# Bias rows written into PSUM by ScalarE in place of a product with a matrix of ones

**Trace summary.** How to read it: one execution, slowest core, us unless ns; L and a number is a source line. 1 busy time by engine, 2 the same in 40 slices (tenths; PEclk the granted TensorE clock), 3 DMA queues, 4 the chain that set the end, 5 groups by cost and what they waited for, 6 DMA issues and landing times. The chain is left out here.

```text
span 2278.4 us, 28514 instructions
## 1 busy us (share of the span) xinstructions
PE 1710.0 (75%) x8954; PEld 1208.7 (53%) x8954; DVE 1477.0 (65%) x3179; ACT 779.1 (34%) x1608; POOL 1294.6 (57%) x1359
## 2 busy tenths in 40 slices
PE   4878888788858888865777667677578887777774
PEld 3556556555547777755667534444366554333332
DVE  4566676666756556567887645555467777676775
ACT  1233233323335445433444422223255554111111
POOL 7767767767336666601111266666366666777555
PEclk9898899989979889877888879888799999999997
DMA  4222232222212222213333322222123232233331
GB/s 113 64 76 71 72 78 77 77 69 77 61 40 61 60 63 68 61 44 95 117 115 98 98 59 77 80 75 81 52 84 99 87 90 86 88 104 98 97 95 43
DMA packets 131466, 179.26 MB, mean 79 GB/s; under 512 B 37525, under 2 KB 54692, under 8 KB 131190
## 3 DMA queue, kind: packets, MB, share of 16 engines
q1 hardware_dynamic: 82886, 135.50, 19.6%
q0 software_dynamic: 37632, 22.27, 5.0%
q10 hardware_dynamic: 10800, 19.67, 2.4%
HBM read 140.74 MB, written 52.91 MB: 85 GB/s over the span
## 5 line engine op out<-in xcount | busy, mean ns | idle before, releaser
L454 POOL DMA_INDIRECT S<-dtab,qcol x588 | 595.8, 1013 | 168.5 <-issue 158.0
L806 PE MATMUL bank<-EB,relw 128*128 128x512 f32 x400 | 215.5, 690 | 49.7 <-DVE EB L1433 49.7
L454 POOL DMA_INDIRECT S<-in_x,srcc x196 | 208.6, 1064 | 59.7 <-issue 59.7
L1170 DVE TENSOR_REDUCE asmall<-NT 128x8 f32<-128x512 f32 x300 | 196.6, 679 | 66.6 <-ACT NT L849 65.7
L454 POOL DMA_INDIRECT D<-in_x,dstc x196 | 199.3, 1017 | 65.0 <-issue 64.6
L514 POOL DMA_INDIRECT out<-S,outc x196 | 202.7, 1034 | 56.0 <-issue 52.6
L441 POOL TENSOR_TENSOR token<-token 1x1 f32<-1x1 f32 x125 | 36.6, 293 | 341.4 <-DMA S<-dtab,qcol 153.4
L587 PEld LDWEIGHTS bank<-folded,NT 128*128 128x128 f32 x1600 | 221.3, 200 | 9.0
L587 PE MATMUL bank<-folded,NT 128*128 128x128 f32 x1600 | 220.8, 283 | 0.0
L594 PE MATMUL bank<-w,S 128*128 128x128 f32 x300 | 67.4, 365 | 181.3 <-DMA S<-dtab,qcol 142.1
L1244 DVE TENSOR_TENSOR_SCAN EB<-stream,carry,EB 64x512 f32<-64x512 f32 x150 | 192.2, 1282 | 12.5 <-POOL EB L498 8.9
(11 more groups left out here) (216 smaller groups left out, 3488.6 us busy)
## 6 DMA issues: line engine op xcount, KB each, us to landing
NT<-in_xT SPq DMA_DIRECT2D x100, 256.0 KB, 3.2
out<-NT SPq DMA_DIRECT2D x100, 256.0 KB, 2.1
stream<-keep_flat SPq DMA_DIRECT2D x150, 128.0 KB
dtab<-EB ACTq DMA_DIRECT2D x50, 256.0 KB, 3.0
stream<-low_flat SPq DMA_DIRECT2D x50, 256.0 KB, 3.5
w<-high_flat SPq DMA_DIRECT2D x50, 256.0 KB, 3.9
S<-dtab,qcol POOLq DMA_INDIRECT x588
near<-src_flat SPq DMA_DIRECT2D x50, 150.0 KB
```

The costliest lines, as they stand in the source:

```text
L454: pool.indirect_dma_start(chunk_rows(dest, c, s), None, source, bass.IndirectOffsetOnAxis(ap=index[:, c * TPC + s:c * TPC + s + 1], axis=0 ...
L806: mm = pe.matmul(bank[5 + h][:, :], relw[:, i, g, :, :].rearrange("p k m -> p (k m)"), low_x[i][h], start=i == 0, stop=i == 1)
L1170: dve.tensor_reduce(asmall[:, layer, 0, :], rows64(node_sq[layer]), AX.X, ALU.add).then_inc(signal(f"a_ss{layer}", i), 1)
```

**Old kernel.**

| what | before |
|---|---|
| profiled execution, time | 2280.22 us |
| its span | 2278.4 us |
| PE busy | 1710.0 us (75%) |
| DVE busy | 1477.0 us (65%) |
| ACT busy | 779.1 us (34%) |
| POOL busy | 1294.6 us (57%) |
| granted TensorE clock, mean | 0.885 |

**Reference program.**

```python
def _L0_gnn_ref(x, edge_index, edge_attr, W_src, b_src, W_tgt, b_tgt, ...):
    x_source = x @ W_src.T + b_src
    x_target = x @ W_tgt.T + b_tgt
    ...
    e = jax.nn.relu(e)
    msg = e[:, None] * x_source[src]
    return jax.ops.segment_sum(msg, tgt, num_segments=x.shape[0]) + x_target

def _L1_gnn_ref(feature, src, dst, W_out, b_out, attn_w, res_W, res_b):
    ...
    h = jax.ops.segment_sum(a[:, None] * z[src], dst, num_segments=n)
    return h + (feature @ res_W + res_b)
...
x = _layernorm(x + _L0_gnn_ref(...), axis=-1)
x = _layernorm(x + _L1_gnn_ref(...), axis=-1)
x = _layernorm(x + _L2_gnn_ref(...), axis=-1)
x = _layernorm(x + _L3_gnn_ref(...), axis=-1)
return x
```

**Change tried.** ScalarE copies the bias row, broadcast over the eight groups, from SBUF into the PSUM bank, and all products of the tile add to what stands there. In node steps and in stages l0 and l1b this replaces the product of ones, 300 in all. Five products prime the banks ahead of the stages concerned. In l1b the S tile alternates between banks 4 and 5, and l2 moves from banks 0 and 1 to banks 2 and 3. The splitting of the bias into bf16 parts on VectorE goes.

```diff
         fcol = sb("fcol", [P, 3])
-        ones_b = sb("ones_b", [P, P], BF16)
         one = sb("one", [1, 1])
         epsc = sb("epsc", [P, 2])
-        brow = sb("brow", [P, 3, CW], BF16)
+        bias_row = sb("bias_row", [P, 3, F])
         NT = sb("NT", [P, 13, CW])
...
             return bass.ds(c * TPC, TPC)
+
+        def bias_rows(i):
+
+            return bias_row[:, i:i + 1, :].broadcast_to([P, 8, F])
...
 
             def tile_product(dest, terms, bias):
 
-                if bias is not None:
-                    pe.matmul(dest[:, :], ones_b[:, :], brow[:, bias, :], start=True, stop=True)
+
                 for j in range(4):
                     for n, (rows, weight) in enumerate(terms):
                         mm = pe.matmul(quarter(dest, j), quarter(rows, j), weight,
-                                       start=bias is None and n == 0, stop=True, skip_group_check=True)
+                                       start=not bias and n == 0, stop=True, skip_group_check=True)
                 return mm
 
             def turn(dest, rows):
...
                 if block(i - 3):
                     pe.wait_ge(*done("a_r", i - 3))
-                    tile_product(bank[3], [(node_r, cen)], None).then_inc(signal("a_c2", i - 3), 1)
+                    tile_product(bank[3], [(node_r, cen)], False).then_inc(signal("a_c2", i - 3), 1)
                 if block(i):
                     pe.wait_ge(*done("a_in", i))
-                    pe.wait_ge(*done("a_x1", i - 1))
-                    tile_product(bank[0], [(node_in[i % 2], M0)], 0).then_inc(signal("a_c0", i), 1)
+                    pe.wait_ge(*done("a_b0", i))
+                    tile_product(bank[0], [(node_in[i % 2], M0)], True).then_inc(signal("a_c0", i), 1)
 
             def node_second(i):
...
                 if block(i - 1):
                     pe.wait_ge(*done("a_x1T", i - 1))
-                    pe.wait_ge(*done("a_x2", i - 2))
-                    tile_product(bank[1], [(node_x1T, M1)], 1).then_inc(signal("a_c1", i - 1), 1)
+                    pe.wait_ge(*done("a_b1", i - 1))
+                    tile_product(bank[1], [(node_x1T, M1)], True).then_inc(signal("a_c1", i - 1), 1)
                 if block(i - 2):
                     pe.wait_ge(*done("a_x2T", i - 2))
...
 
             pe.wait_ge(sem("fold_used"), 7)
-            pe.wait_ge(sem("brow"), 3)
             pe.wait_ge(sem("table"), 1)
             pe.wait_ge(sem("base"), 6)
             pe.wait_ge(sem("src_runs"), 1)
+            pe.wait_ge(sem("bias_rows"), 1)
+
+            def prime(banks):
+
+                for i in banks:
+                    mm = pe.matmul(bank[i][:, :], eye, w[:, 0:4, :].rearrange("p n m -> p (n m)"), start=True, stop=True)
+                mm.then_inc(sem("primed"), 1)
+
+            prime((0, 1))
 
             def look(c, g):
...
                     pe.wait_ge(*done("l0_scan", b))
-                    tile_product(bank[7], [(D[:, cs(b)], M0), (agg, cen)], 0).then_inc(signal("l0_cD", b), 1)
+                    pe.wait_ge(*done("l0_biasD", b))
+                    tile_product(bank[7], [(D[:, cs(b)], M0), (agg, cen)], True).then_inc(signal("l0_cD", b), 1)
                 if chunk(f):
...
                 if chunk(m):
-                    pe.wait_ge(*done("l0_eg", m))
-                    tile_product(bank[6], [(xsT[m % 2], M0)], 0).then_inc(signal("l0_cS", m), 1)
+                    pe.wait_ge(*done("l0_biasS", m))
+                    tile_product(bank[6], [(xsT[m % 2], M0)], True).then_inc(signal("l0_cS", m), 1)
                 if chunk(b):
...
 
 
+            pe.wait_ge(sem("l1_dve"), 1)
+            pe.wait_ge(*done("l1a_sc", CH - 1))
+            prime((4, 5, 6))
             for t in range(CH + 1):
                 if chunk(t):
-                    pe.wait_ge(*done("l1b_S", t - 1))
-                    tile_product(bank[5], [(S[:, cs(t)], M1)], 1).then_inc(signal("l1b_cS", t), 1)
+                    pe.wait_ge(*done("l1b_biasS", t))
+                    tile_product(bank[4 + t % 2], [(S[:, cs(t)], M1)], True).then_inc(signal("l1b_cS", t), 1)
                 for i in nodes("l1b", t, CH + 1):
                     node_step(i)
...
                     pe.wait_ge(*done("l1b_scan", t))
-                    pe.wait_ge(*done("l1b_D", t - 1))
-                    tile_product(bank[6], [(D[:, cs(t)], M1), (agg2[t % 2], WOC)], 2).then_inc(signal("l1b_cD", t), 1)
+                    pe.wait_ge(*done("l1b_biasD", t))
+                    tile_product(bank[6], [(D[:, cs(t)], M1), (agg2[t % 2], WOC)], True).then_inc(signal("l1b_cD", t), 1)
             pe.wait_ge(*done("l1b_S", CH - 1))
...
             beside = NODES["l1b"][1]
-            pe.wait_ge(*done("a_x1", beside - 1))
-            pe.wait_ge(*done("a_x2", beside - 2))
+            pe.wait_ge(*done("a_x1T", beside - 2))
+            pe.wait_ge(*done("a_r", beside - 3))
...
                     pe.wait_ge(*done("l2_D", b - 1))
-                    tile_product(bank[0], [(D[:, cs(b)], cen), (rD, cen)], None).then_inc(signal("l2_cD", b), 1)
+                    tile_product(bank[2], [(D[:, cs(b)], cen), (rD, cen)], False).then_inc(signal("l2_cD", b), 1)
                 if chunk(f):
...
                               ).then_inc(signal(f"a_sd{layer}", i), 1)
 
+            def bias_in(dest, i):
+
+                return act.activation(rows64(dest[:, :]), bias_rows(i), ACT.Copy)
+
             def node_first(i):
                 if block(i - 1):
...
                     act.wait_ge(*done("a_c1", i - 2))
                     act.activation(node_x1T, bank[2][:, :], ACT.Copy).then_inc(signal("a_x1T", i - 1), 1)
+                    act.wait_ge(*done("a_x2", i - 2))
+                    bias_in(bank[1], 1).then_inc(signal("a_b1", i - 1), 1)
                 node_square(i - 3, 2)
                 node_square(i, 0)
...
                 node_deviation(i - 3, 2)
                 node_deviation(i, 0)
 
+            def bias_next(i):
+                if block(i):
+                    act.wait_ge(*done("a_x1", i - 1))
+                    bias_in(bank[0], 0).then_inc(signal("a_b0", i), 1)
+
             def node_third(i):
+                bias_next(i + 1)
                 node_square(i - 1, 1)
                 if block(i - 2):
                     act.wait_ge(*done("a_y", i - 2))
...
             act.wait_ge(sem("fold_used"), 7)
             act.wait_ge(sem("table"), 1)
+            act.wait_ge(sem("bias_rows"), 2)
+            act.wait_ge(sem("primed"), 1)
+            bias_next(0)
 
             for t in range(CH + 2):
                 f, m, b = t, t - 1, t - 2
                 ns = nodes("l0", t, CH + 2)
+                if chunk(b):
+                    act.wait_ge(*done("l0_msg", b))
+                    bias_in(bank[7], 0).then_inc(signal("l0_biasD", b), 1)
                 if chunk(m):
                     act.wait_ge(*done("l0_z2", m))
...
                     act.wait_ge(*done("l0_msg", m - 1))
                     act.activation(eg, bank[6][:, :], ACT.Relu, bias=col("b3")).then_inc(signal("l0_eg", m), 1)
+                    act.wait_ge(*done("l0_eg", m))
+                    bias_in(bank[6], 0).then_inc(signal("l0_biasS", m), 1)
                 for i in ns:
                     node_second(i)
...
 
 
+            def bias_S(c):
+                if chunk(c):
+                    act.wait_ge(*done("l1b_S", c - 2))
+                    bias_in(bank[4 + c % 2], 1).then_inc(signal("l1b_biasS", c), 1)
+
+            act.wait_ge(sem("primed"), 2)
+            bias_S(0)
             for t in range(CH + 1):
                 f, b = t, t - 1
                 if chunk(f):
-                    ln_square("l1b", "S", bank[5][:, :], sqS, "l1b_cS", f)
+                    ln_square("l1b", "S", bank[4 + f % 2][:, :], sqS, "l1b_cS", f)
                 if chunk(b):
                     ln_dev("l1b", "D", b)
...
                     store_tab("l1b", 2, b, dn[b % 2])
                     turn_D("l1b", b, bank[7])
-                if chunk(f):
+                bias_S(t + 1)
+                if chunk(f):
+                    act.wait_ge(*done("l1b_D", f - 1))
+                    bias_in(bank[6], 2).then_inc(signal("l1b_biasD", f), 1)
                     ln_square("l1b", "D", bank[6][:, :], sqD, "l1b_cD", f)
...
 
-            full = msg[:, 0:3 * P].rearrange("p (n m) -> p n m", n=3)
-            dve.wait_ge(sem("consts"), 6)
-            dve.wait_ge(sem("table"), 1)
-            dve.tensor_copy(full, bank[5][:, 0:3 * P].rearrange("p (n m) -> p n m", n=3)).then_inc(sem("bias_rows"), 1)
+            dve.tensor_copy(bias_row[:, :, :], bank[5][:, 0:3 * P].rearrange("p (n m) -> p n m", n=3)[:, :, 0:F]
+                            ).then_inc(sem("bias_rows"), 1)
             dve.wait_ge(sem("bias_rows"), 1)
-            dve.tensor_tensor(full[:, 2, :], full[:, 2, :], full[:, 1, :], ALU.add).then_inc(sem("bias_rows"), 1)
-            for part in range(3):
-                r0 = 32 * part
```

(36 more changed lines are left out.)

**Estimate beforehand.** Where node blocks run beside edge work, a chain through VectorE and ScalarE was taken to bind, not TensorE. Terms summed to about +69 us, less some 10 for low clock, about +59: 2340 us, range 2295 to 2395.

**Outcome.** Run time went up by 4.6%.

The change makes the kernel slower: 2384.41 us (2378.44 to 2391.62, eight runs) against 2280.06 us (2274.76 to 2285.77) before, a ratio of 1.0457 with a 95% interval of 1.0438 to 1.0475. That is 104 us more, inside the range that was forecast and 44 us above its centre. The profiled execution took 2385.57 us, its span is 2383.8 us.

A forecast was written before the change was run, and what follows sets the result against it.

The forecast's parts named there:

- the direction: Whole kernel: slower, given a chance of 0.84, against 0.11 for faster and 0.05 for within 0.2%.
- the term for l1b: Stage l1b: 16 node blocks and two more writes per chunk give about +18 us.
- The node step: Stage l3: bank 0 write delays the layer-1 square, step 6.43 to 7.2 us; 0.8 us on 33 blocks, +26 us.
- The product of ones: TensorE: 0.21 us each rather than the recorded 417 ns; removing 300 frees some 63 us, mostly off the path.
- l1a: +20 forecast: Stage l1a: the longer node step on 37 blocks gives +30 us, of which gathers that bound parts hide 10.
- The clock: Stretches where the clock is low and TensorE does bind: some 10 us taken off the sum.
- l0 and setup: +5 forecast: l0 about +8 us, its write delaying the square root and TensorE giving part back; setup -3, no bias splitting.

**Why the direction was right and the largest term was wrong.**

The main cause of the 104 us is where the bias writes stand in ScalarE's program, not what they cost. In l1b the write for the D tile stands behind the whole node step, with which it has nothing to do, and TensorE waits for it. In the node step the write for the next block stands ahead of a square that could run at once, and waits for x1, so that VectorE waits for the square. With the two placed otherwise, and all 300 writes kept, the kernel took 2286.16 us, a ratio of 1.0028 (1.0013 to 1.0042) to the kernel before: by the ratios 98 of the 104 us are gone, and the priming products and moved banks are still in it. With only the D write of l1b moved ahead of the node step it took 2317.33 us; with only the write of the node step moved behind the square and the relu, 2345.71 us.

That the time fell inside the forecast range of 2295 to 2395 us is in part luck: the term for l1b was 67 us too low and that for l1a 28 us too high, and the range was wide enough for the rest.

- **The node step.** The forecast was that this write delays the layer-1 square and makes a step of 6.43 us in l3 one of 7.2 us. It is 7.10 us, and 6.42 us once the write stands behind the square and the relu. The mechanism was right and the size nearly so: l3 grew by 22.9 us where 26 were forecast. The Trainium skill says in "PSUM — Partial Sum Buffer", section "Engine vs sequencer instructions", that the queues of ScalarE, VectorE and GpSimd are strict first-in, first-out. The trace agrees: ScalarE idled 1.06 us for x1 and started the square at 1913.66 us, though the record of the product into its bank ends at 1911.42.
- **The product of ones is cheap and off the path.** It was taken at 0.21 us in place of its recorded 417 ns, 63 us for the 300; from start to start they sum to 74 us, as some ran at the lower clock. In "TensorE: Matmul & The Clock Gate", section "Back-to-back issue gap", the Trainium skill puts the gap of an isolated product at full clock at columns over 2.4 plus 2.5 ns, 216 ns for 512 columns, and that of a sustained stream at about 131 ns; this trace, with 0.21 us, agrees with the first. That the freed time is worth next to nothing held: with both writes placed otherwise the kernel is still 0.28% slower than before.
- **l1a: +20 forecast, -7.8 measured.** The step that failed is that the longer chain of the node step sets the pace there, with 10 of 30 us hidden by gathers. None of the 30 shows. From 690 to 975 us TensorE waited for gathered rows 38.5 us before and 29.2 us after, and from 665 to 985 us VectorE waited for TensorE's node products 82.7 us before and 52.0 us after, so the delayed square had room. That it fits into these waits is argued from the two traces and not shown by a run; why the stage even became shorter is open. With the write moved behind the square it took 333.5 us (335.8 before, 328.0 in the changed kernel).
- **l1b: +18 forecast, +84.9 measured.** This is the term that put the forecast 44 us too low. The sum counted the 16 node blocks and something for two more writes in each chunk. It did not follow the D write in program order: ScalarE comes to it only behind the whole node step, the copy of the turned D tile and the S write, although its bank had been free for some 8 us (VectorE's last read of it ended at 1090.42 us, the write began at about 1098.5). TensorE came to the D tile 0.43 us after the start of the turn before it, and 4.72 us after it in the changed kernel. With that one write ahead of the node step l1b took 311.5 us in place of 380.2, and with both orders mended 295.7 (295.3 before).
- **A wait costs only what its cover leaves.** VectorE's two scans cover about 3 us. The kernel before with its D products made to wait for the turned copy alone, 1.83 us idle, took 2276.32 us, no more than before. With two scratch copies more in the line, idle 2.87 us in chunks with a node block, it took 2334.23 us, 2.3% slower, without any bias write in it.
- **The clock, which the forecast had as a gain.** It took 10 us off for stretches at a low clock, where TensorE would bind and so profit. It went the other way: the mean granted clock in l1b fell from 0.87 to 0.77. Before, the D products of the 15 chunks behind a node block came 0.22 us apart, at full clock, and those of the other 10 mostly 0.43 us apart, at half; in the changed kernel all 25 came 0.43 us apart, 15 of them behind 3.6 to 4.12 us of idle time. When other products filled that stretch in the chunks with a node block, while the D products still started 4.72 us after the turn, l1b fell by 30 us, to 349.9, and the kernel to 2354.6 us, a ratio of 1.0337 (1.0320 to 1.0354) to the kernel before. With filling the D products of 14 of the 15 ran at full clock. So the lower clock in these chunks goes with the idle stretch and makes the wait dearer.
- **l0 and setup: +5 forecast, +7.0 measured**, of which -4.7 is setup. The first copy of l1a, with which l0 ends, starts between 668.9 and 673.8 us in three kernels with the products of ones and between 675.9 and 681.3 us in four that are as the changed one up to there. So a cost is there, but its size is known only to some 5 us, and where in l0 it arises wasn't tried.

How much of the clock's cost falls on the chunks without a node block wasn't tried by itself.

**What to carry to other kernels.**

Before work is moved to an engine that is idle two thirds of the time, list that engine's program around the new instruction: it costs what the instructions ahead of it wait for, and what the instructions behind it are made to wait. Put such a write where its target is free and its inputs are already there, and compare its latest harmless start with the work that covers it on the waiting engine. A long wait on TensorE can cost twice, once as idle time and once as slower products behind it: here filling the wait in some chunks, without shortening it, gave 30 us of l1b back.

**What the runs showed of the hardware.**

- The length of the idle stretch just ahead does not settle TensorE's level. Behind 1.83 us (products of l1b waiting for the turned copy, chunks with a node block) they came 0.22 us apart, full clock, in all 15 such chunks. Behind 2.87 us (products held by scratch copies, same chunks) they did so in five of 15 and came 0.43 us apart for most of the tile in ten. In the chunks without a block of the latter kernel, behind 1.81 to 2.20 us, and of the changed kernel, behind 1.79 us, they came mostly or always 0.43 us apart.
- With one more wait (the products of l1b waiting for the turned copy) the mean granted clock of l1b was 0.95 in place of 0.87, and the kernel took no longer: 2276.32 us, ratio 0.9988 (0.9976 to 1.0000). Why the clock was higher there isn't shown.
- A ScalarE copy of a broadcast row from SBUF into a PSUM bank, 128x512 in fp32, took 598 ns in the mean, like its copies from PSUM to SBUF (597 ns for most). Two of them back to back took 1.11 us.
